# Attention main loop taken two images at a time, with one step of relative logits after the older pair is weighed, and the stores of queries and keys spread over the loop

## What was changed

The engines' loops go in steps of two items. PE's order in one step becomes: logits by query of item 2n, the weighing of pair n-2, one `rel` step (in the first 11 of 16 steps), logits by query of item 2n+1, then logits by key of both, and in three steps a second `rel`. ACT and DVE follow with their own orders. The copy of a relative logit on ACT comes before the exponentials of its step; the subtraction on DVE comes after the maxima of item 2n+1, and that of a second `rel` after the maxima of the next step's first item. ACT's wait for the stored relative logits is made once, before step 28, instead of before steps 21, 28 and 35. The stores of the second quad's queries and keys move from ahead of the loop into items 9 to 18, those of the third quad into items 23 to 50.

```diff
-    LAG = 4
+    STEPS, LAG = IMAGES // 2, 2
     REL = 14
-    REL_STEPS = (1, 2, 3, 4, 5, 6, 7, 8, 10, 12, 14, 16, 18, 20)
+    REL_FIRST = (0, 2, 4, 6, 7, 8, 9, 10, 11, 12, 13)
+    REL_SECOND = (1, 3, 5)
...
-                    if i % 5 == 3 and i < 50:
-                        store_qk(2, i // 25, [i // 5 % 5])
...
+                    if 9 <= i < 19:
+                        store_qk(1, (i - 9) // 5, [(i - 9) % 5])
+                    if 23 <= i < 53 and i % 3 == 2:
+                        store_qk(2, (i - 23) // 15, [(i - 23) // 3 % 5])
+                    quad, at = divmod(i, 2 * B)
+                    if quad < QUADS - 1 and at in (8, 22):
+                        store_rel(quad + 1, at // 22)
...
-                for half in range(2):
-                    store_qk(1, half)
-                for i in range(IMAGES + LAG + 1):
+                for i in range(IMAGES + 2 * LAG + 1):
                     main_step(i)
...
-                for i in range(IMAGES + LAG):
-                    if i < IMAGES:
-                        logits_by_query(i)
-                    if i in rel_of_step:
-                        rel(rel_of_step[i])
-                    if i > LAG and (i - LAG) % 2 == 1:
-                        weigh_values(i - LAG - 1)
-                    if 1 <= i <= IMAGES:
-                        logits_by_key(i - 1)
+                for n in range(STEPS + LAG):
+                    if n < STEPS:
+                        logits_by_query(2 * n)
+                    if n >= LAG:
+                        weigh_values(n - LAG)
+                    if n in rel_first:
+                        rel(rel_first[n])
+                    if n < STEPS:
+                        logits_by_query(2 * n + 1)
+                        logits_by_key(2 * n)
+                        logits_by_key(2 * n + 1)
+                    if n in rel_second:
+                        rel(rel_second[n])
...
-                    if r >= REL and r % 7 == 0 and r > REL:
-                        act.wait_ge(rel_stored, 32 * (r // 7))
+                    if r == 2 * REL:
+                        act.wait_ge(rel_stored, 128)
...
+                for n in range(STEPS + LAG):          # ACT
+                    if n >= LAG:
+                        keep_even(n - LAG)
+                    if n in rel_first:
+                        rel(rel_first[n])
+                    if n < STEPS:
+                        exponentials(2 * n)
+                        exponentials(2 * n + 1)
+                    if n in rel_second:
+                        rel(rel_second[n])
...
+                for n in range(STEPS + LAG):          # DVE
+                    if n < STEPS:
+                        maxima(2 * n)
+                    if n - 1 in rel_second:
+                        rel(rel_second[n - 1])
+                    if n >= LAG:
+                        keep_odd(n - LAG)
+                    if n < STEPS:
+                        maxima(2 * n + 1)
+                    if n in rel_first:
+                        rel(rel_first[n])
+                    if n >= 9 and n % 4 == 1:
+                        reciprocals((n - 9) // 4)
```

More of the change, by code:

```diff
@@ L852, in kept_rows @@
             return o_quad[p // 2][row:row + 64, b * T:(b + 1) * T]
-        rel_of_step = {2 * B * quad + at: REL * (quad + 1) + j for quad in range(QUADS - 1) for j, at in enumerate(REL_STEPS)}
+        rel_first, rel_second = ({B * quad + at: REL * (quad + 1) + j for quad in range(QUADS - 1) for at, j in enumerate(order)}
+                                 for order in (REL_FIRST, REL_SECOND))
         def first_order(rel, item):
@@ L968, in main_step @@
                         load(p, part + PARTS, piece)
-                    if i % 5 == 3 and i < 50:
-                        store_qk(2, i // 25, [i // 5 % 5])
[L971 to L975, removed]
+                    if 9 <= i < 19:
[5 more added lines that the diff above has]
+                        store_rel(quad + 1, at // 22)
+                    n = (i - 2 * B - 2 * len(REL_FIRST) - 1) // 4
+                    if i == 2 * B + 2 * len(REL_FIRST) + 1 + 4 * n and 0 <= n < NT:
                         if n == 0:
@@ L984, in main_step @@
                         load_sums((i - 14) // 8)
-                    if i >= 21 and i % 8 == 5:
-                        store_reciprocals((i - 21) // 8)
+                    if i >= 22 and i % 8 == 6:
+                        store_reciprocals((i - 22) // 8)
                 for half in range(2):
@@ L1048, in _ @@
                 pool.memset(v_flat[:TH, 2 * B * VW:], 0.0).then_inc(ones_ready, 1)
[L1049 to L1052, removed]
+                for h in range(2 * PAIRS):
                     split_reciprocals(h)
@@ L1139, in logits_by_key, with weigh_values @@
                     last.then_inc(t_summed, 1)
[L1141 to L1146, removed]
+                def weigh_values(pair):
+                    p, b = divmod(2 * pair, B)
+                    pe.wait_ge(p_ready, 2 * pair + 2)
+                    if pair >= 1:
+                        pe.wait_ge(even_kept, pair)
+                        pe.wait_ge(odd_kept, pair)
                     for keys in range(2):
@@ L1152, in weigh_values @@
                                 last = pe.matmul(ps[row:row + 32, O_BANK, :T], v_flat[:TH, place:place + 32],
-                                                 probs[(g + odd) % SLOTS][:TH, head, keys * T:keys * T + T],
+                                                 probs[(2 * pair + odd) % SLOTS][:TH, head, keys * T:keys * T + T],
                                                  start=keys == 0, stop=keys == 1, skip_group_check=True)
@@ L1265, in _, with keep_even, exponentials @@
                 last_order(item, value)
-                def keep_even(g):
-                    act.wait_ge(o_summed, g // 2 + 1)
-                    if g == 2 * B:
+                def keep_even(pair):
+                    act.wait_ge(o_summed, pair + 1)
+                    if pair == B:
                         act.wait_ge(qk_stored[1], 160)
[L1270 to L1283, removed]
+                    act.activation(kept_rows(2 * pair), ps[:64, O_BANK, :T], ACT.Copy).then_inc(even_kept, 1)
+                def exponentials(g):
+                    act.wait_ge(t_summed, g + 1)
+                    if g >= SLOTS:
+                        act.wait_ge(o_summed, (g - SLOTS) // 2 + 1)
+                    banks = ps[:TH, T_BANK + 2 * (g % 2):T_BANK + 2 * (g % 2) + 2, :TB]
+                    act.activation(probs[g % SLOTS][:TH, :, :], banks, ACT.Exp).then_inc(p_ready, 1)
+                for n in range(STEPS + LAG):
[8 more added lines that the diff above has]
+                        rel(rel_second[n])
                 for n in range(NT):
@@ L1306, in rel, with keep_odd, maxima @@
                     dve.tensor_tensor(rel_out(r, 64), rel_sums(r), rel_out(r, 0).bitcast(f32), ALU.subtract).then_inc(rel_low, 1)
-                def keep_odd(g):
-                    dve.wait_ge(o_summed, g // 2 + 1)
-                    if g == 2 * B + 1:
+                def keep_odd(pair):
+                    dve.wait_ge(o_summed, pair + 1)
+                    if pair == B:
                         dve.wait_ge(qk_stored[1], 160)
-                    dve.tensor_copy(kept_rows(g), ps[64:128, O_BANK, :T]).then_inc(odd_kept, 1)
+                    dve.tensor_copy(kept_rows(2 * pair + 1), ps[64:128, O_BANK, :T]).then_inc(odd_kept, 1)
+                def maxima(g):
+                    dve.wait_ge(s_summed, g + 1)
+                    if g >= 2:
+                        dve.wait_ge(t_summed, g - 1)
+                    dve.tensor_reduce(mt[:TH, g % 2, :], ps[:TH, S_BANK:S_BANK + 2, :TB].rearrange("p c (h k) -> p c h k", h=2),
+                                      AXIS.X, ALU.max, negate=True).then_inc(max_ready, 1)
                 def reciprocals(h):
@@ L1349, in divide @@
                     if n == 0:
-                        dve.wait_ge(even_kept, IMAGES // 2)
-                        dve.wait_ge(odd_kept, IMAGES // 2)
+                        dve.wait_ge(even_kept, STEPS)
+                        dve.wait_ge(odd_kept, STEPS)
                     if n >= 2:
```

## The program it belongs to

```python
attn = jnp.einsum('bnqd,bnkd->bnqk', q, k) * scale
rel_h = jnp.einsum('bnhwc,hkc->bnhwk', qr, Rh)      # Rh, Rw: 14 x 14 tables of relative positions
rel_w = jnp.einsum('bnhwc,wkc->bnhwk', qr, Rw)
attn = attn + (rel_h[..., :, None] + rel_w[..., None, :]).reshape(attn.shape)
attn = jax.nn.softmax(attn, axis=-1)
out = jnp.einsum('bnqk,bnkd->bnqd', attn, v)
return out.reshape(b, h, w, c) @ proj_w.T + proj_b
```

## Where the time went without the edit

| | |
|---|---|
| time, median of 3 runs (lowest to highest) | 1836.53 us (1831.34 to 1839.41) |
| the profiled execution: its time, its span | 1837.3 us, 1834.8 us |
| PE busy, share of the span | 1470.4 us, 80% |
| DVE busy | 1112.0 us, 61% |
| ACT busy | 763.6 us, 42% |
| POOL busy | 429.3 us, 23% |
| mean granted clock of TensorE | 0.767 |
| DMA queue 1, share of 16 engines' span | 31.0% |

### Its profile

How to read it: one execution, slowest core, us unless ns; L and a number is a source line. 1 busy time by engine, 2 the same in 40 slices (tenths; PEclk the granted TensorE clock), 3 DMA queues, 4 the chain that set the end, 5 groups by cost and what they waited for, 6 DMA issues and landing times. The chain is left out here.

```text
span 1834.8 us, 49543 instructions
## 1 busy us (share of the span) xinstructions
PE 1470.4 (80%) x19315; PEld 1248.7 (68%) x19315; DVE 1112.0 (61%) x3772; ACT 763.6 (42%) x1702; POOL 429.3 (23%) x686
## 2 busy tenths in 40 slices
PE   4768888888875967767977999899988786877887
PEld 4767777777764846656765667688875675665766
DVE  7877777777787435444656674544436643534554
ACT  3633333333345523333434333555552652433442
POOL 2712222222252100000032210556650310000004
PEclk9955555555567978888986569999995796978998
DMA  3000000000013683546615303422334565544932
GB/s 86 1 20 4 4 4 4 4 4 4 4 40 96 157 241 98 150 108 137 126 42 165 107 14 143 138 79 90 92 92 144 163 151 198 143 117 103 182 73 59
DMA packets 71586, 164.46 MB, mean 90 GB/s; under 512 B 17698, under 2 KB 42730, under 8 KB 68860
## 3 DMA queue, kind: packets, MB, share of 16 engines
q1 hardware_dynamic: 65980, 148.44, 31.0%
q0 software_dynamic: 5376, 12.85, 2.3%
HBM read 93.84 MB, written 67.42 MB: 88 GB/s over the span
## 5 line engine op out<-in xcount | busy, mean ns | idle before, releaser
L1279 ACT ACTIVATE l_arena<-l_ps 98x784 f32<-98x784 f32 x192 | 158.4, 825 | 321.8 <-PE l_ps L1137 319.9
L514 PE MATMUL gru_ps_r<-gru_hp,gru_wp 128*128 128x16 f16 x3920 | 199.9, 176 | 67.9 <-DVE gru_hp L489 67.9
L1337 DVE TENSOR_REDUCE l_mt<-l_ps 98x4 fp32r<-98x784 f32 x192 | 187.1, 974 | 87.3 <-PE l_ps L1116 85.3
L514 PEld LDWEIGHTS gru_ps_r<-gru_hp,gru_wp 128*128 128x128 f16 x3920 | 150.6, 106 | 88.3 <-DVE gru_hp L489 88.3
L1116 PE MATMUL l_ps<-l_arena,l_arena 128*98 128x196 f32 x768 | 122.1, 287 | 89.0 <-DVE l_mt L1337 86.3
L514 PE MATMUL gru_ps_n<-gru_hp,gru_wp 128*128 128x16 f16 x3920 | 191.2, 174 | 0.0
L1306 DVE TENSOR_TENSOR l_arena<-l_ps,l_arena 56x448 fp32r<-56x448 f32 x84 | 64.7, 772 | 207.7 <-ACT l_arena L1244 207.5
L1116 PEld LDWEIGHTS l_ps<-l_arena,l_arena 128*98 128x98 f32 x768 | 98.0, 190 | 103.5 <-DVE l_mt L1337 84.4
L514 PEld LDWEIGHTS gru_ps_n<-gru_hp,gru_wp 128*128 128x128 f16 x3920 | 150.0, 104 | 0.0
L580 ACT ACTIVATE gru_reset<-gru_ps_r,gru_unscale 128x32 f32<-128x32 f32 x196 | 56.3, 287 | 216.2 <-PE gru_ps_r L514 216.2
L1041 POOL CAST l_rec_parts<-l_sums 98x32 fp32r<-98x32 f32 x24 | 5.0, 210 | 563.8 <-DVE l_sums L1316 563.8
(11 more groups left out here) (378 smaller groups left out, 4072.0 us busy)
## 6 DMA issues: line engine op xcount, KB each, us to landing
l_arena<-qk SPq DMA_DIRECT2D x96, 294.0 KB
qk<-l_arena SPq DMA_DIRECT2D x48, 392.0 KB, 6.1
rel<-l_arena SPq DMA_DIRECT2D x24, 686.0 KB
l_arena<-rel SPq DMA_DIRECT2D x48, 343.0 KB
qk<-l_arena SPq DMA_DIRECT2D x12, 784.0 KB, 11.5
l_arena<-in_experts_dram SPq DMA_DIRECT2D x8, 1152.0 KB, 7.6
l_arena<-x SPq DMA_DIRECT2D x24, 294.0 KB, 6.5
l_arena<-x SPq DMA_DIRECT2D x24, 196.0 KB, 3.0
```

Source lines behind the costliest of these rows:

```text
L514: last = pe.matmul(out[:, b, B * m:B * m + B], wp[:, wi, g, m, :], hp[:, b, part, B * k:B * k + B], start=False, stop=True, skip_group_che ...
L1279: act.activation(probs[g % SLOTS][:TH, :, :], banks, ACT.Exp).then_inc(p_ready, 1)
L1337: dve.tensor_reduce(mt[:TH, i % 2, :], ps[:TH, S_BANK:S_BANK + 2, :TB].rearrange("p c (h k) -> p c h k", h=2), AXIS.X, ALU.max, negate=Tru ...
```

## Timing with the edit

New time over old: 0.919, so faster.

The changed kernel took 1685.87 us (median of 4 runs, 1685.26 to 1689.12), the kernel before 1835.16 us beside it (4 runs). The ratio is 0.919, with a 95% interval of 0.9165 to 0.9214: 149 us faster. The profiled execution took 1685.86 us, its span was 1683.3 us.

The account below looks back on a forecast made before the run. PE was taken to set the main loops' pace once the circle was cut: 33 us saved per loop, 66 in both, less 12 us for second relative steps, net about 56 us; forecast 1780 us, range 1750 to 1810.

Parts of the forecast that it names:

- The circle from ACT's late copy over DVE's subtraction and maxima back to PE: First 64 items of each main loop: engines' orders form a circle; DVE waits 30.5 us of 55 us for ACT's copy.
- Two items' logits by key as what covers the copy: Main loops: with the circle cut, logits by key of two items cover ACT's copy and DVE's subtraction; no separate size.
- The stores of queries and keys cost little: Main loops: moved stores cost little, as the DMA share was 0.65 there.
- The price of a relative step: First 64 items of each loop: 28 relative steps of six matmuls at 0.36 us are 60 us.
- The sum: First 64 items of each loop: 120 us for items plus 60 us for relative steps, 180 us instead of 213.
- The waits of second relative steps: Each loop: the bank is not free for the next step's first one; 6 at about 1 us, 12 us in all.
- The price of the items: First 64 items of each loop: 1.88 us each, 120 us, read from the first loop's last third.
- The time of the first 64 items before: Each main loop of the kernel before: about 213 us, at clock 0.80 to 0.82.
- The waits for stored relative logits: Main loops: the repeated waits go too with the change; no size given.
- The strongest other way: Each loop: 26 waits of some 0.8 us for maxima, 42 us, lower clock: 1838 us; within 0.5% 0.04, slower 0.04.

## Looking back

### Why the prediction was right in its direction and wrong in its size

The main cause of the 149 us is the order of ACT's program. In the kernel before, ACT copied a relative logit behind an exponential that depends on logits by key which PE makes only after the relative step; DVE's subtraction, the next maxima and PE's next logits by query stood behind the copy. With that copy alone moved ahead of the exponential, in the old loop of one item per step, the kernel took 1751.1 us, 83 us less; with the copy alone moved back behind the exponentials, the changed kernel took 1791.66 us, 106 us more. The rest came from two waits of the same kind, an engine held in program order by a transfer: ACT's waits for stored relative logits, gone with one edit (43 us more, to 1707.93 us), and DVE's wait for the sums ahead of its reciprocals, which come two items later now (23 us more, to 1685.14 us; by the loops of the two traces 21 us). These three edits together give the whole gain: the changed kernel took 1685.87 us.

- **The circle from ACT's late copy over DVE's subtraction and maxima back to PE: right.** The prediction read it from DVE's 30.5 us of waiting for the copy in 55 us, and both edits above bear it out.
- **Two items' logits by key as what covers the copy: not needed.** The loop of one item per step reached 1685.14 us with the three edits.
- **The stores of queries and keys cost little: right.** With them put back where they were, the changed kernel took 1682.58 us.
- **The price of a relative step: wrong, and the step that failed.** The sum took six matmuls at 0.36 us, 2.16 us each, and so 60 us of PE's time in each loop that the change could not save. But 0.36 us is the length of one matmul's record, and the records overlap. In the timeline of the kernel before, the six of one step begin 0.19 to 0.21 us apart (1563.83, 1564.02, ... 1564.84), and the next work begins at 1565.05: 1.22 us. In another step they begin about 0.12 us apart:

```profile
765.97 0.28 PE L1102 MATMUL l_ps<-l_arena,l_arena 128*56 128x224 f32 x1
766.09 0.28 PE L1103 MATMUL l_ps<-l_arena,l_arena 128*56 128x224 f32 x1
766.21 0.28 PE L1101 MATMUL l_ps<-l_arena,l_arena 128*56 128x224 f32 x1
766.33 0.29 PE L1102 MATMUL l_ps<-l_arena,l_arena 128*56 128x224 f32 x1
```

  After the change, the 28 steps of the first loop add up to 28.4 us, each taken from the start of its first matmul to the start of PE's next work, and those of the second to 28.8 us: 1.0 us a step, where the sum had 2.16. That is 32 us too much in each loop, 64 in both. This agrees with the Trainium skill, TensorE: Matmul & The Clock Gate, section Back-to-back issue gap, by which the spacing of matmuls, not the length of one, sets the sustained rate.
- **The waits of second relative steps: right.** The prediction added six waits of about 1 us per loop, because the bank is not free when the step after a second one wants it. In the first 64 items of the changed kernel's first loop PE waited just so (total us, times, longest):

```profile
PE l_ps L1100 <- DVE l_arena L1314: 6.3, 6, 1.7
```

- **The price of the items: somewhat too high.** The first maxima of that loop begin at 642.9 us and the 65th at 788.9: 146.0 us, less 28.4 and 6.3 leave 1.74 us for each of the 64 items, where the sum had 1.88, read from the last third of the loop, which has no relative steps. PE waited 4.2 us for maxima in the last 31 items of the changed kernel, but only 3.0 us in these 64. This is 9 us a loop, 18 in both.
- **The time of the first 64 items before: a little short.** The prediction had about 213 us, but the two windows that it added hold only 33 and 27 maxima, 60 items. From the first maxima to the 65th it was 221.3 us in the first loop and 217.1 us in the second, 12 us more in both. The prediction's terms, 33 us less in each loop and 12 us back, give 54 us, though it wrote 56; with 64, 18 and 12 more that is about 148 us, against 147.7 us measured in the loops.
- **The waits for stored relative logits were named without a price.** With ACT waiting for them once instead of three times in each attention, and nothing else changed, the kernel before took 1814.68 us, 22 us less; with the copy moved as well, the same edit was worth 43 us. The wait for the sums was not seen at all. The sum still held the gain from both, because it asked what the loop would take without any such waits.
- **The strongest other way did not come.** The prediction feared that in 26 steps of each loop the second item's logits wait some 0.8 us for the first item's maxima, and that this idle time pulls the clock down. One weighing took 0.87 us at granted clock 1.00, but PE waited for maxima only 14.4 us in 54 places over both loops, 0.27 us each, and the last third of the loops kept clock 1.00.

The granted clock went with the gaps: 0.85 in the loops before, 0.91 with the copy moved, 0.95 and 0.97 with one wait for the stores as well, 1.00 with all three edits. From the kernel before to the changed one, PE's busy time in the loops fell by 44 us with it, for the same matmuls. No run changed the clock without the gaps, so what the clock alone is worth stays open.

### What to carry to other kernels

Where engines run in program order, follow one value around all of them: a short copy queued behind an instruction that depends on work laid after the copy's own source makes a circle, and one moved call can be worth more than a new loop. To price work on TensorE, take the distance between starts in the timeline, not the mean length of a record. A wait off the bottleneck can be worth more once the loop runs faster: ACT's four waits for stores grew from 20.8 to 52.8 us when the circle was cut.

### What the runs showed of the hardware

The same relative step cost differently by the layout that it reads and writes; no run changed the layout alone. At granted clock 1.00, with rows of 14 contiguous values, its matmuls began 0.12 us apart (kernel before, from 751.03 us of the span); with the two axes exchanged (values 14 apart), they began 0.20 to 0.21 us apart (from 805.78 us). At granted clock 0.50 the contiguous ones began about 0.19 us apart (from 770.36 us), the others still 0.21 us (from 824.91 us), so only the contiguous ones lost by the lower clock. ACT's copy took 0.54 us and DVE's subtraction 0.62 us with contiguous rows, and about 0.93 us each with the axes exchanged, for the same 56x448 values.
